# Weighted values of the first attention in four column tiles, and row maxima of the weights in other places

**Profiler page.** One profiled execution on the slowest core, in us unless ns is written; L12 is line 12 of the kernel. 1 busy time (PEld: TensorE's weight loads), 2 busy tenths in 40 slices (PEclk: granted clock), 3 DMA queues, 4 the chain that ended last, 5 costly groups with the idle time before them and its releaser, 6 DMA issues.

```text
span 173.4 us, 2768 instructions; the slowest of 8 cores (168.9 to 173.4 us)
## 1 busy us (share of the span) xinstructions
PE 156.4 (90%) x1058; PEld 128.9 (74%) x1058; DVE 126.5 (73%) x227; ACT 95.5 (55%) x168; POOL 15.7 (9%) x22
## 2 busy tenths in 40 slices
PE   7499898899999995999999999999769996969893
PEld 7267785788888884746998999975448796658893
DVE  0447859999888985634555676989999969984543
ACT  4347679579998835923540211174632967648600
POOL 8201000000002000000000520000000014700000
PEclk9958999999999999579999999999965999987999
DMA  6799999919999999999999999999960000000001
GB/s 120 170 310 342 319 331 346 322 43 273 278 329 278 389 258 331 338 329 348 306 202 275 282 302 355 314 333 333 308 171 9 0 0 0 4 2 0 0 0 60
DMA packets 9454, 37.76 MB, mean 218 GB/s; under 512 B 929, under 2 KB 2465, under 8 KB 7682
## 3 DMA queue, kind: packets, MB, share of 16 engines
q1 hardware_dynamic: 9442, 37.60, 69.0%
HBM read 37.33 MB, written 0.26 MB: 217 GB/s over the span
## 4 chain that ended last, share of the span: by engine, by line
PE 44%; DVE 20%; ACT 15%; DMA 12%; issue 4%; SPq 3%; DVEq 0%
PE banks L1057 8%; DMA wq<-wq_dram 7%; PE banks L1125 5%; DMA rest<-rest_dram 5%; ACT rest L395 4%; PE banks L1183 4%; PE banks L976 4%; PE banks L930 3%; ACT keys L403 3%; PE banks L915 2%; ACT wfc_raw L502 2%; PE banks L943 2%; PE banks L1004 2%; PE banks L990 2%; PE banks L965 2%
## 5 line engine op out<-in xcount | busy, mean ns | idle before, releaser
L976 PE MATMUL banks<-vals,probsT 128*128 128x66 f32 x128 | 17.0, 276 | 0.0
L976 PEld LDWEIGHTS banks<-vals,probsT 128*128 128x128 f32 x128 | 16.4, 201 | 0.0
L639 DVE TENSOR_REDUCE rawmax<-banks 128x1 f32<-128x512 f32 x16 | 11.0, 690 | 6.7 <-PE banks L958 6.5
L395 ACT ACTIVATE rest<-rest 128x1792 f32<-128x1792 f32 x8 | 13.6, 1704 | 4.0 <-DMA rest<-rest_dram 3.9
L1057 PE MATMUL banks<-xnT,wqkv 128*128 128x128 f32 x128 | 14.7, 276 | 0.0
L1057 PEld LDWEIGHTS banks<-xnT,wqkv 128*128 128x128 f32 x128 | 14.4, 192 | 0.1
L930 PE MATMUL banks<-ones 128*128 128x128 f32 x90 | 13.1, 301 | 1.1 <-DVE ones L608 1.1
L915 PE MATMUL banks<-cth,wkh 128*128 128x512 f32 x24 | 11.1, 462 | 2.7 <-DVE ctl L588 2.7
L596 DVE SCALAR_TENSOR_TENSOR keys<-banks,col_biases,keys 64x512 fp32r<-64x512 f32 x16 | 12.0, 750 | 2.1 <-ACT keys L403 1.6
L930 PEld LDWEIGHTS banks<-ones 128*128 128x128 f32 x90 | 12.5, 216 | 1.3 <-DVE ones L608 1.1
L403 ACT ACTIVATE keys<-banks,col_biases 64x512 fp32r<-64x512 f32 x16 | 10.9, 680 | 3.2 <-DMA col_biases<-col_biases_dram 1.7
(11 more groups left out here) (175 smaller groups left out, 354.3 us busy)
## 6 DMA issues: line engine op xcount, KB each, us to landing
rest<-rest_dram SPq DMA_DIRECT2D x14, 896.0 KB, 14.7
wqkv<-wqkv_dram SPq DMA_DIRECT2D x6, 1024.0 KB, 13.8
wfc_raw<-wfc_dram SPq DMA_DIRECT2D x4, 1024.0 KB, 27.5
wpj_raw<-wpj_dram SPq DMA_DIRECT2D x4, 1024.0 KB, 31.2
wout<-wout_dram SPq DMA_DIRECT2D x1, 2048.0 KB, 29.7
wq<-wq_dram SPq DMA_DIRECT2D x1, 1024.0 KB, 12.7
wo<-wo_dram SPq DMA_DIRECT2D x1, 1024.0 KB, 15.8
ctx_raw<-ctx_dram SPq DMA_DIRECT2D x3, 256.0 KB, 4.9
```

Of the source, the lines that this page charges most:

```text
L395: act.activation(rest[(i + 2) % RING][:], rest[(i + 2) % RING][:], ACT.Copy, scale=0.0, accum_out=nansum[:, B * PAIRS + k - 1:B * PAIRS + ...
L639: dve.tensor_reduce(rawmax[n % 2][:], S_ps[n % 2][:], X, ALU.max, negate=True).then_inc(rawmax_ready, 1)
L976: mm = pe.matmul(O_ps[g % 2][:, (j % 4) * 2 * VW:(j % 4 + 1) * 2 * VW], probsT[n % 2][:, c * P:(c + 1) * P], pair, start=(c == 0), stop=(c ...
```

**Old kernel.**

| | before |
|---|---|
| time, median of 3 executions | 176.22 us (176.05 to 181.13) |
| profiled execution | 175.24 us |
| span of its slowest core (core 0) | 173.4 us |
| mean granted TensorE clock of core 0 | 0.931 |
| TensorE busy | 156.4 us (90%) |
| VectorE busy | 126.5 us (73%) |
| ScalarE busy | 95.5 us (55%) |
| chain that ended last | PE 44%, DVE 20%, ACT 15%, DMA 12% |

**Task.**

```python
# x (16, 64, 512), ctx_768 (16, 512, 384), all float32
def xattn(q_in, ctx):              # 16 heads of 32
    q, k, v = heads(q_in @ Wq + bq), heads(ctx @ Wk + bk), heads(ctx @ Wv + bv)
    p = softmax(clip(q @ k.T * 32 ** -0.5, -CLAMP, CLAMP))
    p = where(any(isnan(p)), 1 / 512, p)          # over all 16 batches
    return merge(p @ v) @ Wo + bo
def latent(y):                     # 32 heads of 32, over the 64 rows of x
    q, k, v = heads(y @ w_qkv)
    return layernorm(merge(softmax(q @ k.T * 32 ** -0.5) @ v) @ w_out + b_out) * gamma + beta
def fake_quant(W):                 # per tensor, 8 bits
    s = max(abs(W)) / 127
    return clip(round(W / s), -128, 127) * s
def linear(y, W, b, A, B):
    return y @ fake_quant(W).T + b + 2 * (y @ A.T) @ B.T
x = x + xattn(layernorm(x), ctx_768)
x = x + latent(layernorm(x))
x = x + linear(gelu(linear(layernorm(x), W_fc, ...)), W_proj, ...)
```

**Patch.** The values product is turned round: the values of one head (128 x 32) stand still in one of four column tiles, and 64 columns of turned weights move past, so the outputs come out turned. One call serves two pairs (four heads), and a second set of 16 products with ones as weights gives the sums in the same layout. The transposes of the outputs go; a reciprocal, a product and a bias per call take their place. There is a third buffer for turned weights, and the first maximum's turn uses another bank. There are three warming products for each pair from the twelfth on, where there were two from the fourteenth. In the latent attention two of four maxima of wfc, the first maximum of wpj, the whole maximum, the scale and the rounding on ScalarE stand behind the softmax and the values. A lot of the diff is names, layouts and constants; its core:

```diff
         xn = place("xn", [P, D])
-        outs = keep.over("outs", [P, B, D // 2], F32)
+        probsT_2 = keep.over("probsT2", [P, S], F32)
         xnT = place("xnT", [P, DC, TOK])
...
         keys[0] = cross.place("keys0", [P, PAIRS, S], F32R)
-        vals = [cross.place(f"vals{b}", [P, SC, HEADS, VW]) for b in range(B)]
+        vals = [cross.place(f"vals{b}", [P, SC, HEADS, DH]) for b in range(B)]
         qT = cross.place("qT", [P, DC, TOK])
...
         probs = [cross.place(f"probs{i}", [P, S]) for i in range(2)]
-        probsT = [cross.place(f"probsT{i}", [P, S]) for i in range(2)]
+        probsT = [cross.place(f"probsT{i}", [P, S]) for i in range(2)] + [probsT_2]
         wv_raw = cross.place("wv_raw", [P, CC, D])
...
+        CHUNKS = B * DC
+
+
+        def probs_taken(n):
+
+            return pv_ready, (n - 3) // 2 + 1
+
...
-            return (S_ps[1], S_ps[0])[w][:, 0:P]
+            return (O_ps[1], S_ps[0])[w][:, 0:P]
...
                 else:
-                    act.copy(vals[b][:, u, :, 0:DH], unit_bank(w)[:].rearrange("p (h d) -> p h d", h=HEADS)).then_inc(v_ready, 1)
+                    act.copy(vals[b][:, u], unit_bank(w)[:].rearrange("p (h d) -> p h d", h=HEADS)).then_inc(v_ready, 1)
...
                 act.wait_ge(turned, n + 1)
-                act.wait_ge(pv_ready, n - 1)
-                act.copy(probsT[n % 2][:], T_ps[n % 2][:]).then_inc(copied_by_act, 1)
+                act.wait_ge(*probs_taken(n))
+                act.copy(probsT[n % 3][:], T_ps[n % 2][:]).then_inc(copied_by_act, 1)
...
             lexp(1)
-            act.wait_ge(scale_step, 3)
-            fc_round(0)
             values(0)
...
             lexp(3)
-            fc_round(1)
             values(1)
...
             copy_lturned(3)
-            fc_round(2)
             take_louts(1)
+            act.wait_ge(scale_step, 3)
+            for i in range(3):
+                fc_round(i)
             act.wait_ge(lora_loaded, DMA)
...
                 dve.wait_ge(turned, n + 1)
-                if n >= 2:
-                    dve.wait_ge(pv_ready, n - 1)
-                dve.tensor_copy(probsT[n % 2][:], T_ps[n % 2][:]).then_inc(copied_by_dve, 1)
-
-            def take_outputs(g):
-
-                b, half = g // 2, g % 2
-                dve.wait_ge(pv_ready, 4 * g + 4)
-                o = O_ps[g % 2][:, 0:8 * VW].rearrange("p (j e d) -> p j e d", j=4, e=2)
-                dve.reciprocal(rsum[:], o[:, :, 0, DH]).then_inc(sum_inverted, 1)
-                dve.wait_ge(sum_inverted, g + 1)
-                for e in range(2):
-                    rows = slice(64 * e, 64 * e + 64)
-                    dst = outs[rows, b, half * P:(half + 1) * P].rearrange("p (h e) -> p h e", h=4)
-                    dve.tensor_tensor(dst, o[rows, :, e, 0:DH], rsum[rows].unsqueeze(2).to_broadcast((64, 4, DH)), ALU.mult).then_inc(out_taken, 1)
-
-            def bias_outputs(g):
-
-                b, half = g // 2, g % 2
-                chunks = slice(2 * half, 2 * half + 2)
-                dve.wait_ge(outs_turned, g + 1)
-                dve.tensor_tensor(at[:, chunks, b, :], U[b][:, half * P:(half + 1) * P].rearrange("p (k q) -> p k q", k=2),
-                                  bv[:, chunks].unsqueeze(2).to_broadcast((P, 2, Q)), ALU.add).then_inc(at_biased, 1)
+                if n >= 3:
+                    dve.wait_ge(*probs_taken(n))
+                dve.tensor_copy(probsT[n % 3][:], T_ps[n % 2][:]).then_inc(copied_by_dve, 1)
+
+            def take_outputs(t):
+
+                b, k = t // DC, t % DC
+                dve.wait_ge(pv_ready, t + 1)
+                dve.reciprocal(rsum[t % 2][:], O_ps[t % 2][:, Q:2 * Q]).then_inc(sum_inverted, 1)
+                dve.wait_ge(sum_inverted, t + 1)
+                dve.tensor_tensor(at[:, k, b, :], O_ps[t % 2][:, 0:Q], rsum[t % 2][:], ALU.mult).then_inc(out_scaled, 1)
+                dve.wait_ge(out_scaled, t + 1)
+                dve.tensor_scalar(at[:, k, b, :], at[:, k, b, :], bv[:, k:k + 1], None, ALU.add).then_inc(at_biased, 1)
...
                     see_rest(SEEN_BESIDE_BY_DVE[n])
-                if n % 4 == 2 and n > 4:
-                    take_outputs(n // 4 - 1)
+                if n % 2 == 0 and n > 3:
+                    take_outputs(n // 2 - 2)
                 if n == 12:
...
                 if n == 14:
-                    bias_outputs(0)
-                    bias_outputs(1)
                     dve.wait_ge(uniform_turned, 1)
...
             dve.tensor_reduce(anynan[:], isnan[:], X, ALU.max).then_inc(nan_step, 1)
-            bias_outputs(2)
+            take_outputs(CHUNKS - 2)
             dve.wait_ge(nan_summed, 1)
             dve.wait_ge(uniform_ready, 1)
-            dve.wait_ge(at_biased, 3)
-            choose(slice(0, 2), slice(0, 2))
-            choose(slice(2, 4), slice(0, 1))
-            take_outputs(3)
-            bias_outputs(3)
-            dve.wait_ge(at_biased, 4)
-            choose(slice(2, 4), slice(1, 2))
+            dve.wait_ge(at_biased, CHUNKS - 1)
+            choose(slice(0, 3), slice(0, 2))
+            choose(slice(3, 4), slice(0, 1))
+            take_outputs(CHUNKS - 1)
+            dve.wait_ge(at_biased, CHUNKS)
+            choose(slice(3, 4), slice(1, 2))
             dve.wait_ge(x_biased, 1)
...
-            for i in range(4):
+            for i in range(2):
                 fc_part(i)
-            whole_max(0)
             lmaximum(0)
             lmaximum(1)
-            scales(0)
             lnormalise(0)
             lnormalise(1)
-            pj_part(0)
+            values(0)
             lmaximum(2)
             lmaximum(3)
-            values(0)
             lnormalise(2)
...
             values(1)
-            for i in range(2):
-                fc_whole(i)
+            for i in range(2, 4):
+                fc_part(i)
+            whole_max(0)
+            pj_part(0)
+            scales(0)
             for i in range(1, 4):
...
             whole_max(1)
-            fc_whole(2)
+            for i in range(3):
+                fc_whole(i)
             dve.wait_ge(a_high, 2)
...
-            def weighted_values(n):
-                b, j, g = n // PAIRS, n % PAIRS, n // 4
-                pe.wait_ge(*turned_copied(n))
+            def weighted_values(t):
+                b, k = t // DC, t % DC
+                pe.wait_ge(*turned_copied(2 * t))
+                pe.wait_ge(*turned_copied(2 * t + 1))
                 pe.wait_ge(v_ready, 4 * b + 4)
-                if j % 4 == 0 and g >= 2:
-                    pe.wait_ge(out_taken, 2 * (g - 1))
-                for c in range(SC):
-                    pair = vals[b][:, c].rearrange("p (g e j) d -> p g j e d", g=2, e=2)[:, j // 4, j % 4]
-                    mm = pe.matmul(O_ps[g % 2][:, (j % 4) * 2 * VW:(j % 4 + 1) * 2 * VW], probsT[n % 2][:, c * P:(c + 1) * P], pair,
-                                   start=(c == 0), stop=(c == SC - 1))
+                if t >= 2:
+                    pe.wait_ge(out_scaled, t - 1)
+                for part in range(2):
+                    for c in range(SC):
+                        for i in range(4):
+                            probs_of = probsT[(2 * t + i // 2) % 3][:, c * P + i % 2 * Q:c * P + (i % 2 + 1) * Q]
+                            weights = ones[:, 0:DH] if part else vals[b][:, c, 4 * k + i, :]
+                            mm = pe.matmul(O_ps[t % 2][DH * i:DH * (i + 1), part * Q:(part + 1) * Q], weights, probs_of, start=(c == 0), stop=(c == SC - 1))
                 mm.then_inc(pv_ready, 1)
-
-            def turn_outputs(g):
-
-                b, half = g // 2, g % 2
-                pe.wait_ge(out_taken, 2 * (g + 1))
-                pe.transpose(U[b][:, half * P:(half + 1) * P], outs[:, b, half * P:(half + 1) * P], ident[:]).then_inc(outs_turned, 1)
...
                     unit(w)
-                if n >= 13:
+                if n >= 11:
                     pe.wait_ge(*used_up(len(UNITS) - 1))
-                    keep_warm(2, U[1])
+                    keep_warm(3, U[1])
                 if n >= 1:
                     turn_probs(n - 1)
-                if n >= 2:
-                    weighted_values(n - 2)
+                if n % 2 == 1 and n >= 3:
+                    weighted_values(n // 2 - 1)
                 if 10 <= n < 10 + CC:
...
                     turn_uniform()
-                    turn_outputs(0)
-                    turn_outputs(1)
             turn_probs(N - 1)
-            weighted_values(N - 2)
-            turn_outputs(2)
-
             pe.wait_ge(nan_step, 2)
+            pe.wait_ge(*turned_copied(N - 2))
             pe.matmul(T_ps[0][:, 0:1], ones[:], anynan[:], start=True, stop=True).then_inc(nan_summed, 1)
-            weighted_values(N - 1)
+            weighted_values(CHUNKS - 1)
...
             pe.wait_ge(at_ready, 2)
-            project_attention(0, range(0, 2))
-            turn_outputs(3)
-            project_attention(1, range(0, 2))
+            project_attention(0, range(0, 3))
```

(34 more changed lines are left out.)

**After the run.** New time over old: 1.071, so slower.

The kernel became slower: 190.5 us (median of 4 executions, 186.84 to 194.67) against 178.68 us for the kernel before, run beside it. In some executions of any kernel here the cores of one die run at a lower clock and the whole takes some per cent longer, so the medians mix both kinds and the ratios compare the other executions alone, called undisturbed. Undisturbed, the changed kernel took 188.27 and 188.97 us against 176.05 and 176.22 us: the ratio is 1.071 (95% interval 1.062 to 1.080), on 176 us a loss of 12.5 us.

What follows compares the result with a forecast made beforehand. It took DMA until 69 us, then TensorE, to bound the first attention, and TensorE, VectorE and ScalarE in turn the latent one. 0 for the values and 5 us lost to the maxima gave 181 us, range 176.5 to 184.5.

Steps and rivals of the forecast that it cites:

- The values product "0, within 2 us either way": First attention: small instructions, turns saved, added warming products and a late copy were counted as 0, within 2 us.
- The prices that I took: Values product: 16 ns (32x64) to 36 ns (128x64) per small tile, so 1.1 to 2.3 us for what takes 1.7.
- The maxima: Latent attention: maxima later in VectorE's queue lose 5 us; a late turn of the wfc maximum could add 1 to 3.
- a start near 146 us: Latent attention: the statistics, behind the three wpj maxima in VectorE's queue, begin near 146 us and not at 141.0.
- The way to the other side: Four column tiles overlap, TensorE's clock stays high from 70 us: 5 us saved before scores, 176 us; within 2% 0.27, faster 0.08.

**Why the direction was right and the size was wrong.**

The prediction forecast a slower kernel, 181 us, with a range up to 184.5; the ratio of 1.071 puts it near 188.5. Two terms made its sum: 0 for the values product, and 5 us for the maxima that now stand later in VectorE's queue. Measured, the values product put into the old kernel alone costs 4.1%, and the moved maxima on top of it take that to 7.1%: about 7.2 and 5.3 us, each with an uncertainty of some 3 us.

- **The values product "0, within 2 us either way" is the step that failed.** Put into the old kernel alone, it costs 4.1% (1.026 to 1.056), about 7 us. The prices that I took were right, at their lower end: 32 narrow instructions take 0.47 to 0.56 us, some 16 ns each, and 64 of them 1.0 us for what took 1.7. What I left out is that the instructions themselves have to come: the change adds 398 matmul instructions with as many weight loads to TensorE's program, most of them in dense bursts. Ahead of the gap a block of about 256 instructions (126 matmul instructions and their weight loads) is used up in 4.1 us (from 86.9 to 90.9 us in core 2), and with DMA full TensorE goes on with the next one only 6.6 to 9.4 us after the block has begun.
- **The main cause of the measured loss is that wait for TensorE's own program:** a gap of 2.5 to 5.3 us in the last values product of all cores, at the same instruction, and all of the second norm and the latent attention stands behind it. Leaving out 96 instructions far ahead of it (three quarters of two early sums) moved it 96 instructions on, into the warming products behind the output projection, and the loss fell from 7.1% to 3.6%. With no loads in flight it shrank to 0.34 us or less. And in each core it ends 1.2 to 1.5 us after a packet of 16 KB of instructions has landed. With the maxima put back as well as the program shortened, the one undisturbed execution took 175.71 us, 0.5% over the kernel before.
- **The gap costs more than its length.** In core 2 the granted clock was 1.00 (2.4 GHz) for the first 2 us in which TensorE stood still, then 0.50 (1.2 GHz) from 93.2 to 99.8 us, and 1.00 again from 100. In every core it fell in the gap or up to 1.0 us behind it. The projection behind took 5.3 us in the mean, where it takes 3.72 in seven cores with the gap moved: 4.3 + 1.6 = 5.9 us, which is close to the 3.5% of 175 us (6.1) that went when the gap was moved.
- **The maxima: the mechanism was right, and the size too where the new values stand in front.** The statistics of the latent output do stand behind the maxima in VectorE's queue, and the stretch from the second norm to them is 48.8 us, as forecast for a start near 146 us. On top of the new values the move makes that stretch 4.9 to 6.2 us longer (from 42.6 to 43.9 us), and the kernel about 5.3 us slower, as forecast (5). In the old kernel, moving only the maxima cost 1.9% (0.5 to 3.2%), 3.3 us. The 5 us were read from the slowest core, where the stretch took 43.9 us before. The other seven took 45.4 to 46.7 already: they reached the weights' loads earlier, and VectorE waited 4.8 to 6.8 us for them where the slowest core waited 3.6. That the new values come later, and so bring the larger price back, I had not foreseen.
- **The way to the other side**, four column tiles that overlap fully, did happen in its first part: the products are as quick as that needs. The 5 us that it was to save before the scores didn't come, not even with the gap moved: the turns of the second norm then still begin 3.3 us later than before (at 96.4 us and not at 93.0, means of the cores).

What makes up these 3.3 us stays open: what is left of the gap in the warming products (0.3 to 3.6 us), the last copy that is now waited for (0.6 us), and three warming products a pair instead of two were not told apart.

**What to carry to other kernels.**

Count an engine's instructions beside their time: many small instructions in a burst, while DMA is full of weights, can run ahead of the fetch of the engine's own program. In the profile it is idle time put down to "issue" in the middle of a run without waits, at the same instruction in every core, and it ends just behind a packet of kind "instruction". To test it, make the program shorter or longer far ahead and see whether the gap moves by that number. Moving work off one path into another engine's queue needs the same care: what stands ahead of the next thing that the path needs there is added to it.

**What the runs showed of the hardware.**

- TensorE's program comes by DMA, in blocks, on a queue of its own. The page of the kernel before shows 8 packets and 0.13 MB for it; after:

```profile
q8 instruction: 11, 0.18, 0.4%
q14 instruction: 4, 0.03, 0.1%
```

  TensorE's matmuls grew from 1058 to 1456, q8 from 8 to 11 packets, and 0.18 MB / 11 is 16 KB for one. The Trainium skill, Runtime: NRT & Kernel Launch, section "Instruction fetch mechanics", says that programs are refilled in blocks of 16 KiB, 256 instructions, and that the next is fetched while the current one runs. The packets of 16 KB and the 252 matmul and weight-load instructions between two gaps agree. The same section calls the cost of crossing a block "mostly hidden", since issue is slower than the fill. Here it isn't: 2.5 to 5.8 us were seen.
- What is late is the start of the packet, not its transfer: it takes 0.9 to 1.4 us either way, but starts 4.4 to 7.1 us after the block ahead of it has begun with DMA busy at 0.84 to 0.98, and 1.3 to 2.0 us after it (in seven cores) with DMA at 0.00 to 0.01. The gap is 2.5 to 5.3 us in the one case and 0.34 us or less in the other. Even with DMA empty the 4.1 us that the 126 matmul instructions last are only just enough. The Trainium skill, DMA: Bandwidth & Descriptors, section "Queues, rings and completion order", says that a DMA engine takes turns between its queues packet by packet. No run here shows the turns.
- A matmul instruction of 64 columns in float32 took 16 ns in column tiles of 32, and 36 ns in tiles of 64 (2.3 us for 64 in the latent attention of the kernel before): the price falls with the width of the tile, as it would where the tiles run beside each other.
